# Mixing block 0 inside the last attention unit, with late row-sum additions on VectorE and pairs of key tiles in three units

## The diff under test

The functions of the mix move from the post stage into a class `Mix`, with buffers of their own laid into the space of the attention's keys, and the attention calls them for block 0 between the tiles of its last unit (`END` is that unit's first tile). The post stage starts with its second step, the mix of block 1 beside the feed-forward net of block 0; the mask of block 1 is also done in the attention. The prefetch of the last stage's data is issued in that step. In the last three units `pair_sum` holds two tiles in place of four. From the first group after the tile of the last maxima on, VectorE adds in GpSimd's place. The last stage's `hid` and `hsel` lie in the keys' space too.

```diff
-    LAG, LEAD, QBUFS = 3, 4.0, 4
+    LAG, LEAD, QBUFS, PAIRED = 3, 4.0, 4, 3
...
-                size = 4 if t >= self.first[u] + nt else 2
+                size = 4 if t >= self.first[u] + nt and u < len(self.units) - self.PAIRED else 2
...
+        self.late = next(k for k, group in enumerate(self.sums) if group[0] > self.all_taken)
...
+        END = plan.first[UNITS - 1]
+        on = nc.alloc_sbuf_tensor_at("a_first_o_in", [P, NE, BLK], F32, offset=first_q_at)
+        ps_gate, ps_cen, ps_var = ps_slot
...  (sync)
+                if t == plan.first[UNITS - 2]:
+                    for stored in o_stored:
+                        held(stored, 16 * 2 * NH)
+                    held(scores_ready, plan.score_end[plan.last(UNITS - QBUFS)])
+                    mixer.load(sp, held, 0, QT, on)
+                if t == END:
+                    held(scores_ready, plan.score_end[END - 1])
+                    mixer.load(sp, held, 1, QT, mixer.o_in[1])
...  (GpSimd)
-            for k, group in enumerate(plan.sums):
+            for k, group in enumerate(plan.sums[:plan.late]):
...
+            held(pack_landed, 16)
+            held(post_landed, 16)
+            held(scores_ready, plan.score_end[END - 1])
+            mixer.mask(pool, held, 0, QT, on)
+            for j in range(QT):
+                mixer.share(pool, held, 0, j)
+            for j in (0, 2):
+                mixer.add_half(pool, held, 0, j)
+            mixer.mask(pool, held, 1, QT, mixer.o_in[1])
+            mixer.not_zero(pool, held, 0, QT, None)
...  (ScalarE)
+                if t == END + 1:
+                    mixer.exponents(act, held, 0, QT)
+                if t == END + 8:
+                    mixer.squares(act, held, 0, QT, ps_cen)
+                if t == END + 10:
+                    mixer.scales(act, held, 0, QT, ps_var)
+            mixer.shift(act, held, 0, QT, None)
             copy_outputs(UNITS - 1)
...  (VectorE)
+            def add(t):
+                k = plan.group_of[t]
+                group = plan.sums[k]
+                if k < plan.late or t == group[0]:
+                    return
+                to, even = pair_sum[k % 2], group[0]
+                _, _, c0, width, diagonal = tiles[even]
+                held(probs_ready, plan.score_end[t])
+                if t == group[1]:
+                    held(l_summed, k - 1)
+                    if diagonal:
+                        dve.tensor_copy(to[:, :, c0:c0 + P], probs[even % PROBS][:, :, c0:c0 + P])
+                        c0 += P
+                    dve.tensor_tensor(to[:, :, c0:width], probs[even % PROBS][:, :, c0:width],
+                                      probs[t % PROBS][:, :, c0:width], ALU.add).then_inc(late_added, 1)
...
+                if t > 0:
+                    add(t - 1)
+                if t == END + 1:
+                    held(post_landed, 16)
+                    link = Links(dve, mixer.links)
+                    mixer.tops(dve, held, link, 0, QT, ps_gate)
+                    mixer.totals(dve, held, link, 0, QT)
+                for j in range(QT):
+                    if t == END + 3 + j:
+                        mixer.weigh(dve, held, 0, j, ps_gate, on)
+            add(TILES - 1)
+            mixer.norm(dve, held, 0, QT, ps_cen)
...  (TensorE)
+                if t == END:
+                    held(post_landed, 16)
+                    held(slot_free, len(plan.slots))
+                    mixer.gate_products(pe, held, 0, QT, ps_gate, on)
+                for j in range(QT):
+                    if t == END + 2 + j:
+                        mixer.spread(pe, held, 0, j, ps_gate)
+                if t == END + 6:
+                    mixer.centre_sx(pe, held, 0, QT, ps_cen)
+                if t == END + 7:
+                    mixer.centre(pe, held, 0, QT, ps_cen)
+                if t == END + 9:
+                    mixer.variances(pe, held, 0, QT, ps_var)
...  (post stage)
-            for s in range(NB + 3):
+            for s in range(1, NB + 3):
                 yield size(s), size(s - 1), size(s - 2), size(s + 1)
...
-                if mix and mix[0] == 0:
+                if mix and mix[0] == 1:
                     prefetch(sp)
```

More of the change, by code:

```diff
@@ L373, in __init__ @@
         self.first.append(len(self.tiles))
-        self.sums, self.sums_end, self.adds_after, adds = [], [], {}, 0
+        self.sums, self.sums_end = [], []
         for u, (b, nt, n) in enumerate(self.units):
@@ L386, in __init__ @@
         self.walk()
+        self.late = next(k for k, group in enumerate(self.sums) if group[0] > self.all_taken)
+        self.adds_after, self.group_of = {}, {}
+        for k, group in enumerate(self.sums):
+            if k in (0, self.late):
+                adds = 0
+            for i in group:
+                self.group_of[i] = k
+                if i > group[0]:
+                    adds += 1
+                    self.adds_after[i] = adds
+            self.adds_after[group[0]] = self.adds_after[group[1]]
     def last(self, u):
@@ L469, in walk @@
                 extra.append(("query", u + self.QBUFS - 1))
+            if taken == len(items) and any(parts):
+                self.all_taken = t
             if turned < len(self.units) and taken >= item_end[turned]:
@@ L477, in walk, with __init__, load, mask @@
         assert taken == len(items) and turned == len(self.units), (taken, turned)
-def attention_program(nc, pack_landed, wp, sxT, kst, vals, shift_scratch, o_scratch, prefetch):
+class Mix:
+    def __init__(self, nc, ctx, wp, keys_at, sxT, o_scratch):
+        sem = lambda name: ctx.enter_context(nc.semaphore(f"x_{name}"))
+        self.w, self.sxT, self.o_scratch = pack_views(wp, PACK_POST), sxT, o_scratch
+        at = lambda name, head, begin, shape: nc.alloc_sbuf_tensor_at(f"x_{name}", shape, F32,
+                                                                     offset=keys_at + 4 * (head * NP + begin))
+        one, four = [P, BLK], [P, NE, BLK]
+        self.o_in = [at("o_in0", 3, 0, four), at("o_in1", 0, 0, four)]
+        self.kept, self.sq = at("kept", 0, 2048, one), at("sq", 0, 2560, one)
+        self.weighed = at("weighed", 1, 0, four)
+        self.shares = [at(f"shares{i}", 1, 2048 + i * BLK, one) for i in range(2)]
+        self.scale, self.normed, self.nz = at("scale", 2, 0, one), at("normed", 2, 512, one), at("nz", 2, 1024, one)
+        self.fx = [at(f"fx{i}", 2, 1536 + i * BLK, one) for i in range(2)]
+        self.spare = [at("hid", 2, 2560, one), at("y", 3, 2048, one), at("fsq", 3, 2560, one)]
+        small = lambda name, shape: ctx.enter_context(nc.sbuf_tensor(f"x_{name}", shape, F32))
+        self.gate = small("gate", [P, QT * NH, NE])
+        self.gtop, self.gsum = small("gtop", [P, QT * NH]), small("gsum", [P, QT * NH])
+        self.o_landed = [sem(f"o_landed{i}") for i in range(2)]
+        (self.kept_ready, self.masked, self.gates_summed, self.gate_asked, self.gate_exp, self.gate_ready, self.shares_ready,
+         self.gate_spread, self.weighed_ready, self.halves_added, self.centred, self.sq_ready, self.var_ready, self.log_ready,
+         self.scale_ready, self.normed_ready, self.fx_ready, self.nz_ready, self.links) = (sem(x) for x in (
+            "kept_ready", "masked", "gates_summed", "gate_asked", "gate_exp", "gate_ready", "shares_ready", "gate_spread",
+            "weighed_ready", "halves_added", "centred", "sq_ready", "var_ready", "log_ready", "scale_ready", "normed_ready",
+            "fx_ready", "nz_ready", "links"))
+    def load(self, sp, held, b, nt, on):
+        if b > 1:
+            held(self.weighed_ready, QT * (b - 1))
+        for n in range(NH):
+            sp.dma_start(on[n * HD:(n + 1) * HD, :, 0:nt * P],
+                         self.o_scratch[b, :, n, 0:nt * P].rearrange("(e d) s -> d e s", d=HD)).then_inc(self.o_landed[b % 2], 16)
+    def mask(self, pool, held, b, nt, on):
+        cols = slice(0, nt * P)
+        held(self.o_landed[b % 2], 16 * NH * (b // 2 + 1))
+        if b > 0:
+            held(self.masked, b)
+        pool.tensor_scalar(self.kept[:, cols], self.sxT[:, b * BLK:b * BLK + nt * P], 0.0, 0.0, ALU.is_equal, ALU.is_equal)\
+            .then_inc(self.kept_ready, 1)
+        held(self.kept_ready, b + 1)
+        pool.tensor_tensor(on[:, :, cols], on[:, :, cols], self.kept[:, cols].unsqueeze(1).to_broadcast([P, NE, nt * P]),
+                           ALU.mult).then_inc(self.masked, 1)
+    def share(self, pool, held, b, j):
+        heads = slice(j * NH, (j + 1) * NH)
+        shape = [P, NE, NH, HD]
+        held(self.gate_ready, b + 1)
+        if QT * b + j > 1:
+            held(self.gate_spread, QT * b + j - 1)
+        pool.tensor_tensor(self.shares[j % 2][:].rearrange("p (e n d) -> p e n d", e=NE, n=NH),
+                           self.gate[:, heads, :].rearrange("p n e -> p e n").unsqueeze(3).to_broadcast(shape),
+                           self.gsum[:, heads].unsqueeze(1).unsqueeze(3).to_broadcast(shape), ALU.mult)\
```

(160 more changed lines are left out.)

145 lines of the change are left out of this document (25 added, 120 removed).

## The program it belongs to

```python
scores = jnp.einsum('bnesd,bntd->bnest', q, k) * d ** 0.5 + causal
att = jax.nn.softmax(scores, axis=-1)
qkv = jnp.einsum('bnest,bntd->bnesd', att, v)
qkv = jnp.where(pad[:, :, None], 0.0, qkv)
out = jnp.transpose(qkv, (0, 1, 3, 2, 4)).reshape(b, nh, s, ne * d)
gs = jax.nn.softmax(jnp.einsum('bnsf,nef->bnse', out, gate_w) + gate_b[None, :, None, :], axis=-1)
mixed = jnp.einsum('bnsed,bnse->bnsd', out.reshape(b, nh, s, ne, d), gs)
resid = sx[jnp.arange(nh), jnp.arange(nh)]
hn = layernorm(mixed + resid, ln_g, ln_b)
...
hx = jnp.where(pm, 0.0, fx @ fc1_w.T + fc1_b)
```

## The kernel as it stood

| quantity | value |
|---|---|
| measured time, median of 3 runs | 2371.93 us (2369.18 to 2380.71) |
| the profiled execution's own time | 2365.62 us |
| its span | 2363.7 us |
| mean granted TensorE clock | 0.943 |
| busy: TensorE, VectorE, ScalarE, GpSimd | 2158.8, 1311.2, 1039.3, 1320.2 us |
| last attention unit | about 1668 to 1703 us |
| post stage begins | about 1720 us |

### Its profile

One profiled execution on the slowest core, in us unless ns is written; L12 is line 12 of the kernel. 1 busy time (PEld: TensorE's weight loads), 2 busy tenths in 40 slices (PEclk: granted clock), 3 DMA queues, 4 the chain that ended last, 5 costly groups with the idle time before them and its releaser, 6 DMA issues. The chain is left out here.

```text
span 2363.7 us, 28969 instructions
## 1 busy us (share of the span) xinstructions
PE 2158.8 (91%) x10734; PEld 1074.2 (45%) x10734; DVE 1311.2 (55%) x2451; ACT 1039.3 (44%) x2033; POOL 1320.2 (56%) x506
## 2 busy tenths in 40 slices
PE   7998769999999999999999999998748998899998
PEld 3555434444444444444445444443234544354555
DVE  4222558778777777777767677654014565123232
ACT  0223225555555566665656566565503445111112
POOL 2000125677788888898888889888844664000000
PEclk9998679999999999999999999999957899899998
DMA  8552312101000000000000000000061000344420
GB/s 302 213 216 66 80 33 57 36 25 33 24 19 19 19 19 19 8 11 15 12 19 11 14 15 1 19 3 6 3 206 36 19 10 1 147 147 151 146 67 7
DMA packets 44810, 133.04 MB, mean 56 GB/s; under 512 B 8312, under 2 KB 21784, under 8 KB 38232
## 3 DMA queue, kind: packets, MB, share of 16 engines
q1 hardware_dynamic: 44296, 130.80, 17.0%
q10 hardware_dynamic: 384, 0.52, 0.1%
HBM read 101.87 MB, written 8.98 MB: 47 GB/s over the span
## 5 line engine op out<-in xcount | busy, mean ns | idle before, releaser
L722 DVE TENSOR_REDUCE a_tops<-ap_slot 128x1 f32<-128x512 f32 (+3 forms) x1428 | 890.9, 672 | 377.5 <-PE ap_slot L808 268.8
L658 ACT ACTIVATE a_probs<-ap_score 128x512 f32<-128x512 f32 x1404 | 774.1, 596 | 613.5 <-PE ap_score L828 576.9
L619 POOL TENSOR_TENSOR a_pair_sum<-a_pair_sum,a_probs 128x2048 f32<-128x2048 f32 (+1 forms) x168 | 664.2, 3953 | 42.2 <-ACT a_probs L658 19.4
L808 PE MATMUL ap_slot<-kst,a_qst 96*128 96x512 f32 (+3 forms) x1568 | 600.2, 408 | 51.6 <-DVE a_tops L722 24.8
L828 PE MATMUL ap_score<-a_qst,kst 98*128 98x512 f32 x1404 | 623.6, 451 | 6.9 <-DMA a_qst<-shift_scratch 5.3
L614 POOL TENSOR_TENSOR a_pair_sum<-a_probs 128x2048 f32<-128x2048 f32 (+3 forms) x136 | 450.5, 3312 | 230.0 <-ACT a_probs L658 228.6
L828 PEld LDWEIGHTS ap_score<-a_qst,kst 98*128 98x128 f32 x1404 | 267.4, 193 | 357.4 <-issue 314.3
L842 PE MATMUL ap_o<-a_probs,vals 128*32 128x512 f32 (+3 forms) x3520 | 401.9, 529 | 8.2 <-ACT a_probs L658 7.0
L808 PEld LDWEIGHTS ap_slot<-kst,a_qst 96*128 96x128 f32 x1568 | 302.8, 197 | 139.5 <-DVE a_tops L722 80.3
L1720 PE MATMUL mp_near<-moe_adj,z 128*128 128x512 f32 (+1 forms) x364 | 172.9, 593 | 0.0
L269 PE MATMUL gp_near<-g_adj,xn 128*128 128x512 f32 (+1 forms) x364 | 153.0, 573 | 16.1 <-DVE xn L170 16.1
(11 more groups left out here) (183 smaller groups left out, 1617.0 us busy)
## 6 DMA issues: line engine op xcount, KB each, us to landing
g_adj<-adj_main SPq DMA_DIRECT2D x12, 1792.0 KB, 6.8
moe_adj<-adj_main SPq DMA_DIRECT2D x12, 1792.0 KB, 6.7
g_adj<-adj_main SPq DMA_DIRECT2D x12, 1536.0 KB, 6.1
moe_adj<-adj_main SPq DMA_DIRECT2D x12, 1536.0 KB, 6.2
a_qst<-a_q_high SPq DMA_DIRECT2D x184, 64.0 KB, 2.0
a_qst<-a_q_low SPq DMA_DIRECT2D x96, 64.0 KB, 2.0
o_scratch<-a_o_tile SPq DMA_DIRECT2D x24, 256.0 KB, 2.4
p_o_in<-o_scratch SPq DMA_DIRECT2D x24, 256.0 KB, 5.5
```

The source lines that it names most:

```text
L619: pool.tensor_tensor(to[:, :, c0:width], to[:, :, c0:width], probs[t % PROBS][:, :, c0:width], ALU.add)\
L658: act.activation(probs[t % PROBS][:, :, j * P:(j + 1) * P], ps_score[k % 3][:].rearrange("p (e s) -> p e s", e=NE), ACT.Exp).then_inc(prob ...
L722: dve.tensor_reduce(to, at, X, ALU.max).then_inc(slot_free, 1)
L808: last = pe.matmul(to[:, i * keys:(i + 1) * keys], qst[u % QBUFS][0:3 * HD, e + i, j * P:(j + 1) * P], kst[0:3 * HD, n, (b if diagonal els ...
```

## Timing with the edit

Run time went down by 1.1%.

The kernel after takes 2347.57 us in the median (2340.98 to 2353.82, 5 runs), against 2371.93 us before: a ratio of 0.9886 with a 95% interval of 0.9853 to 0.992, that is 19 to 35 us less. The two medians lie 24.4 us apart, and by the ratio it is about 27 us. The profiled execution took 2345.84 us, with a span of 2343.9 us and a mean granted clock of 0.945.

The account below looks back on a forecast made before the run. TensorE was taken to limit the last attention unit, and block 0's serial mix chain the post stage's head. Terms -39 + 12 + 6 + 0 - 6 = -27 us took 2371.9 to about 2345 us, range 2332 to 2358.

Parts of the forecast that it names:

- The head of the post stage: Post stage from its start to the first layer: taking out block 0's serial 41.9 us chain, keeping 3 us, gains 39 us.
- The mix's own work in the last unit: Last attention unit: TensorE's share of the moved mix, about 20 us at the low clock, adds 12 us at full clock.
- The waits in the last unit: Last attention unit: gate products wait behind GpSimd's mask, spreads behind VectorE's additions; 6 us allowed.
- The third kind of wait: Last attention unit: the four spreads wait in turn on VectorE behind its additions; part of the 6 us allowed.
- The tail: After the last tile: VectorE's single addition replaces most of the 7.41 us wait for GpSimd's late additions, gaining 6 us.
- The two units before: Two units before the last: eleven more row sums, about 9 us, against 12.6 us of mostly vanishing GpSimd waits; nothing or little gain.
- The feared outcome: VectorE and GpSimd slow one another, stalling TensorE a whole tile each time, and loads queue behind weights; 45 us return, ending at 2378 us.

## Looking back

### Why the prediction was right

**The main cause.** The time fell because the mix of block 0, a serial chain of load, mask, gate products, weighing and norm that had 41.88 us to itself at the head of the post stage, now runs beside the last attention unit, where it costs 23.1 us (the unit took 54.29 us with it and 31.20 us without, both with the late additions and pairs). With the late additions by VectorE and the pairs put into the kernel before, and the mix left in the post stage, the kernel took 2364.05 us, a ratio of 0.9946, and the stages concerned, from the start of the last unit but two to the first layer of the post stage, shrank by 10.48 us; with the mix moved as well they shrank by 30.73 us. So the moved mix gives 20.25 us, two thirds, and the late additions most of the rest. Whole times bear it out: three kernels with the moved mix, timed beside the one without it, took 2340.27 to 2346.34 us against its 2364.05. The prediction of 2345 us (2332 to 2358) had this cause and this sign; 2347.57 us were measured.

**The head of the post stage: 39 us forecast, 41.7 measured.** 41.88 us from the start of the stage to its first layer became 0.19. The prediction held back 3 us, since the mask of block 2 waits for its load and now stands ahead of block 1's shares (the gate's exponents divided by their sum) on GpSimd. In the trace of the kernel after, the shares do come later, 14.0 us after the first layer in place of 11.9, but the mix of block 1 ends only 0.3 us later, 29.83 us after the first layer in place of 29.53. That is not the rule: in three variants with the same post stage it ended 31.24, 32.52 and 32.63 us after, so that 1.7 to 3.1 us of the gain were lost there. The 3 us were a fair allowance.

**The mix's own work in the last unit: 12 us forecast.** At full clock it measures about 10 us: the gate products 3.64 us (in the run in which the mask of block 0 starts about 15 us earlier), four spreads of about 0.6 us each, the centring of the residual 1.02, the centring of the mix 1.88 and the variances 1.02, all as TensorE's time in the traces. This term was sound.

**The waits in the last unit: 6 us forecast, about 11 us measured (8.34 and 2.68). This is the term that was mis-sized.** The prediction said that the gate products stand behind a mask which starts only when the scores of the unit before are done, and that is what the trace shows: 4.51 us. It left out what the wait does to the clock. TensorE did nothing from 1676 to 1680 us, the granted clock then stood at 0.50, the lower of its two levels, until about 1692 us, and the gate products took 6.98 us. With the mask started earlier they took 3.64 us at a clock of 1.00, and the unit was 8.34 us shorter, nearly twice the wait itself; 1.2 us of that were lost again in the stages beside it. The prediction reckoned the work at the full clock, after noting 0.54 for the same work in the post stage. The Trainium skill, in "TensorE: Matmul & The Clock Gate", section "HAM oscillation — how this bites in real kernels", describes the same pattern: a wait for data within a loop throttles the engine, and the next batch of products starts cold. The 0.50 after 4.51 us of standing still agrees with it.

The other part was not foreseen at all. ScalarE loaded another table of functions for the logarithm and 2 us later one more for the exponential behind it, 1.28 us each, in the middle of the last tiles' exponents; TensorE waited 2.93 us for `probs`, and the clock in the stretch from 1720 to 1730 us was 0.69. With the logarithm left out the unit was 2.68 us shorter. The moved functions are the same, but one line of the post stage did not move with them: ahead of its steps ScalarE calls `preload_act_table_set("natural_log_exp_and_others")`, and behind that one load logarithms and exponentials alternate there without another. Whether the same call ahead of the attention would save the two loads was not tried. The third kind of wait, the spreads behind VectorE's additions, was feared and hardly came: 0.9 us for VectorE and 0.5 us for GpSimd's shares in all.

**The tail: 6 us forecast, 8.35 measured.** VectorE's one addition of 2.29 us replaced GpSimd's two of 9.14 us, and the wait of 7.41 us before the last row sums fell to 0.40 us in the run with additions and pairs alone, where the way from the last unit to the post stage was 6.97 us shorter. The rest of the 8.35 us, 1.38 us, is read as a shift of the boundary: after the change ScalarE's copy, which ends the unit in this reading, stands behind the mix's own last step.

**The two units before: nothing or a little forecast, 2.5 us measured.** The waits for GpSimd did go, and the eleven further row sums did cost most of it. With sums over four tiles again in all units the kernel took 2346.34 us, the same within its interval. The pairs are not what made the kernel faster.

**The sum.** The terms were -39, +18 and -6, which is -27 us; in the traces they are -41.7, +21.8, -8.35 and -2.5, which is -30.7 us. The gains were forecast 7.5 us too small and the cost 3.8 us too small, and these errors partly cancel. The whole times give less than the stages, 24.4 us between the medians and about 27 us by the ratio; where the remaining few us go is not shown, so that 2345 came so near 2347.57 is in part luck. The feared outcome, in which each spread and each late addition holds TensorE for a whole tile, did not come about. GpSimd and VectorE do slow each other, but in the last unit TensorE waited 0.9 us for the one and 0.5 us for the other.

### What to carry to other kernels

A serial chain that has a stage's head to itself can be laid beside a stage that keeps one engine busy, and is then worth its length less its work on that engine and the waits that it brings into that engine's queue. Reckon such a wait twice, once for itself and once for the clock that it may cost: here 41.7 us came off the head of the stage and 21.8 came back in the unit. Look at each wait of the moved chain and ask whether its buffers are free earlier: here one wait that the data did not need cost 7.2 us, beside a gain of 30.7 in the same stages. Before moving an activation function among others, see from which table it comes and whether a preload stays behind: here two loads of 1.28 us stood in the way of the last tiles' exponents.

### What the hardware showed beyond expectation

- A wait of 4.51 us of TensorE cost 8.34 us of the unit in which it stood. The 32 gate products (128x16, float32) took 6.98 us at a clock of 0.50 and 3.64 us at 1.00.
- The logarithm and the exponential after it took a table load each within the attention, 1.28 us and 1.28 us, but in the post stage one load of 1.28 us at its start, where the program asks for a set by name (`natural_log_exp_and_others`), served both for all blocks. The Trainium skill, in "ScalarE: Activation LUTs", section "Table sets: the hidden batching unit", says that a logarithm followed by an exponential needs one load, because one set holds both. The post stage agrees with it; the attention, where no set is asked for, does not: with the table in force for its exponentials a load stands ahead of the logarithm, and another ahead of the exponential behind it. Which sets these loads brought the trace does not say.
- GpSimd and VectorE slow each other here, and the one that begins second pays. In the kernel after, the multiplication of block 1's mask began 0.13 us behind an addition of VectorE and took 6.59 us, against 4.50 us for the same shape alone, while the addition kept its 2.29 us:

```profile
1709.87 2.29 DVE L989 TENSOR_TENSOR a_pair_sum<-a_probs 128x2048 f32<-128x2048 f32 x1 [3.20 <-ACT a_probs L875]
1710.00 6.59 POOL L535 TENSOR_TENSOR x_o_in<-x_o_in,x_kept 128x2048 f32<-128x2048 f32 x1
```

In the run with block 0's mask started earlier, that multiplication was first, at 1664.28 us, and kept its 4.55 us; VectorE's addition that began at 1664.84 us took 5.07 us, against 1.22 us alone. Both delays, 2.09 and 3.84 us, come near the time that the two instructions overlapped with the first still running, 2.16 and 3.99 us. The Trainium skill, in "GPSIMD Engine Reference", section "1. Specifications", says that the two share SBUF interfaces and contend when a VectorE instruction has two inputs in SBUF; these additions have two, and the traces agree with it.
